# Two image buffers in turn, and other rates for the side work of a four-layer hybrid kernel

## What was changed

`x0` becomes a list of two image buffers, sample s uses `x0[s % 2]`, and `xa`, the copy of layer 0's result that ScalarE made in the in stage, is gone. The image of sample s+1 is loaded as soon as sample s-1 has ended layer 1. Both tables of rates are changed. Summed over the parts, layer 0 of the next sample gets 3 steps in the in stage (0 before), 11.7 in conv and convb (10.8), 7.2 in proj (0), 16.4 from dt to ln (about 16.8) and 10.5 in c2 (22.5). Layers 2 and 3 of the previous sample get 4 steps in the in stage (12 before), 10.8 in conv and convb (13.5), 7.2 in proj (10.2), and 11.5 in ln and c1 (none).

```diff
-L23_BESIDE = {"in": 3, "conv": 1, "convb": 0.5, "proj": 1.7, "dt": 1, "hs": 1, "wh": 0.8, "nat": 0.8, "ln": 0, "c1": 0, "c2": 0, "se": 0}
-L0_BESIDE = {"in": 0, "conv": 0.6, "convb": 0.6, "proj": 0, "dt": 0.3, "hs": 0.3, "wh": 0.4, "nat": 0.4, "ln": 0.5, "c1": 1, "c2": 0.75, "se": 0}
+L23_BESIDE = {"in": 1, "conv": 0.7, "convb": 0.5, "proj": 1.2, "dt": 1, "hs": 1.1, "wh": 0.9, "nat": 0.9, "ln": 1, "c1": 1.5, "c2": 0, "se": 0}
+L0_BESIDE = {"in": 0.75, "conv": 0.8, "convb": 0.5, "proj": 1.2, "dt": 0.35, "hs": 0.5, "wh": 0.3, "nat": 0.3, "ln": 0.6, "c1": 1, "c2": 0.35, "se": 0}
...
-        x0 = sb("x0", [C, L])
+        x0 = [sb("x0", [C, L]), sb("x1", [C, L])]
...
-        xa = sb("xa", [C, L])
...
             spread(0)
-            move(1)
-            for s in range(NB):
+            sp.wait_ge(ev["setup"], 1)
+            load(1)
+            for s in range(1, NB):
+                spread(s)
                 if s + 1 < NB:
-                    spread(s + 1)
-                if s + 2 < NB:
-                    move(s + 2)
+                    sp.wait_ge(ev["l1_out"], s)
+                    load(s + 1)
...
                 fn(junk, x, ACT.Square, bias=t[:, 1:2], accum_out=t[:, 2:3]).then_inc(ev[g + "_sq"], 1)
-                if g == "g1":
-
-                    fn(xa[:, :], x, ACT.Copy).then_inc(ev["x_moved"], 1)
...
-                if g == "g1":
-                    dve.wait_ge(ev["x_moved"], s + 1)
-                    x = xa[:, :]
...
-                v.scalar_tensor_tensor(xb[:, :], t3, tiny[0:C, 11:12], xa[:, :], mul, add).then_inc(ev["l1_out"], 1)
+                v.scalar_tensor_tensor(xb[:, :], t3, tiny[0:C, 11:12], x0[s % 2][:, :], mul, add).then_inc(ev["l1_out"], 1)
```

More of the change, by code:

```diff
@@ L103 @@
  b_tr b_x8 up up16 up8 dn dn16 fo res_out fin
- x_moved dve_a act_a dve_b act_b dve_c act_c""".split()
+ dve_a act_a dve_b act_b dve_c act_c""".split()
 OWN = {"act_a": 1, "act_b": 2, "act_c": 4, "dve_a": 8, "dve_b": 53, "dve_c": 30, "s_own": 11 * NT}
 PREPARE = 12
-L23_BESIDE = {"in": 3, "conv": 1, "convb": 0.5, "proj": 1.7, "dt": 1, "hs": 1, "wh": 0.8, "nat": 0.8, "ln": 0, "c1": 0, "c2": 0, "se": 0}
-L0_BESIDE = {"in": 0, "conv": 0.6, "convb": 0.6, "proj": 0, "dt": 0.3, "hs": 0.3, "wh": 0.4, "nat": 0.4, "ln": 0.5, "c1": 1, "c2": 0.75, "se": 0}
+L23_BESIDE = {"in": 1, "conv": 0.7, "convb": 0.5, "proj": 1.2, "dt": 1, "hs": 1.1, "wh": 0.9, "nat": 0.9, "ln": 1, "c1": 1.5, "c2": 0, "se": 0}
+L0_BESIDE = {"in": 0.75, "conv": 0.8, "convb": 0.5, "proj": 1.2, "dt": 0.35, "hs": 0.5, "wh": 0.3, "nat": 0.3, "ln": 0.6, "c1": 1, "c2": 0.35, "se": 0}
 SETUP = 16 * (len([n for n, _, _ in WEIGHTS if not n.startswith("pair")]) + len(CONSTS) - 1)
@@ L299, in load @@
             def load(s):
-                sp.dma_start(x0[:, :], x_dram[bass.ds(s, 1), :, :].rearrange("a c l -> (a c) l")).then_inc(ev["x_in"], 16)
+                sp.dma_start(x0[s % 2][:, :], x_dram[bass.ds(s, 1), :, :].rearrange("a c l -> (a c) l")).then_inc(ev["x_in"], 16)
             load(0)
@@ L313, in _ @@
                 sp.dma_start(b2r[i][:, :], w[f"r_b2_{i}"].broadcast_to([128, C])).then_inc(ev["setup_w"], 16)
-                sp.dma_start(xa[:, (i - 2) * HID:(i - 1) * HID], w[f"w_1_{i}"][:, :]).then_inc(ev["setup_w"], 16)
+                sp.dma_start(x0[1][:, (i - 2) * HID:(i - 1) * HID], w[f"w_1_{i}"][:, :]).then_inc(ev["setup_w"], 16)
                 sp.dma_start(z[0][:, (i - 2) * 3 * C:(i - 1) * 3 * C], w[f"w_2_{i}"][:, :]).then_inc(ev["setup_w"], 16)
[L317 to L321, removed]
             def pool_rows(at, *steps):
@@ L727, in layer0 @@
                 act.wait_ge(ev["x_in"], s * 16 + 16)
-                yield from group_norm("g0", s, x0[:, :], pooled[:, :], own_a)
+                yield from group_norm("g0", s, x0[s % 2][:, :], pooled[:, :], own_a)
                 for _ in range(5 + 2 + NPAIR + 1):
@@ L734, in layer1_in @@
                 own.start()
-                yield from group_norm("g1", s, x0[:, :], rows(21, 1, C), own)
+                yield from group_norm("g1", s, x0[s % 2][:, :], rows(21, 1, C), own)
                 act.wait_ge(ev["pad_zero"], s * 2 + 1)
@@ L1010, in layer0 @@
                 dve.wait_ge(ev["x_in"], s * 16 + 16)
-                yield from group_norm("g0", s, x0[:, :], p3[:, 1:1 + HW, 1:1 + HW], 1.0 / 9.0, own_a)
+                yield from group_norm("g0", s, x0[s % 2][:, :], p3[:, 1:1 + HW, 1:1 + HW], 1.0 / 9.0, own_a)
                 yield "layer0"
@@ L1039, in layer0 @@
                 for h, cs in halves:
-                    v.scalar_tensor_tensor(x0[:, cs], px[0:C, cs], col("bias0", 0, C), x0[:, cs], add, add) \
+                    v.scalar_tensor_tensor(x0[s % 2][:, cs], px[0:C, cs], col("bias0", 0, C), x0[s % 2][:, cs], add, add) \
                         .then_inc(ev["l0_out"], 1)
@@ L1061, in layer1_in @@
                 dve.wait_ge(ev["l0_out"], s * 2 + 2)
-                yield from group_norm("g1", s, x0[:, :], rows(20, 1, C), 1.0, own)
+                yield from group_norm("g1", s, x0[s % 2][:, :], rows(20, 1, C), 1.0, own)
                 yield "in"
@@ L1291, in prepare @@
                     o(v.tensor_copy(b2r[i][:, :], b8[:, 8:8 + C]))
-                    o(v.tensor_copy(w1q[i][:, :], xa[:, (i - 2) * HID:(i - 1) * HID], saturate=False))
+                    o(v.tensor_copy(w1q[i][:, :], x0[1][:, (i - 2) * HID:(i - 1) * HID], saturate=False))
                     o(v.tensor_copy(w2q[i][:, :], z[0][:, (i - 2) * 3 * C:(i - 1) * 3 * C], saturate=False))
```

## The program it belongs to

```python
# layer 0: average pool, then a bilinear form per pixel
p = avg_pool3x3(group_norm(x))                    # (1024, 96) per image
t = einsum('lc,ocd->lod', p, weight * mask)
x = x + einsum('lod,ld->lo', t, p) + bias
# layer 1: in_proj 96 -> 384 (xi, z); depthwise 3x3 + silu on xi (192)
#   four-direction scan over the pixels (B, C, dt from x_proj), LayerNorm, times z
#   c1 1x1 192 -> 384 + bn + relu; c2 depthwise 3x3 + bn + relu; c3 1x1 384 -> 96
#   squeeze and excite; x = x + t + t * s
# layers 2 and 3, on tokens (1024, 96):
t = t + (q @ k.T * 16 ** -0.5) @ v @ Wff + bff    # 6 heads, no softmax
t = t + W2(relu(W1(LN(t))))                       # fp8e5 operands, fp16 results
```

## The kernel as it stood

| | |
|---|---|
| time, median of 3 | 1288.6 us (1279.11 to 1289.98) |
| profiled execution, its time and its span | 1298.74 us, 1297.0 us |
| TensorE matmul busy | 883.1 us, 68% |
| VectorE busy | 692.9 us, 53% |
| ScalarE busy | 336.1 us, 26% |
| layer 0 pair on VectorE (line 1034) | 156 x 1256 ns |
| layer 0 pair on TensorE (line 390) | 624 x 644 ns |
| depthwise tap on VectorE (line 1052) | 160 x 1174 ns |
| granted TensorE clock over the span | 0.814 |

### One profiled run, no edit

How to read it: one execution, slowest core, us unless ns; L and a number is a source line. 1 busy time by engine, 2 the same in 40 slices (tenths; PEclk the granted TensorE clock), 3 DMA queues, 4 the chain that set the end, 5 groups by cost and what they waited for, 6 DMA issues and landing times.

```text
span 1297.0 us, 9350 instructions
## 1 busy us (share of the span) xinstructions
PE 883.1 (68%) x3243; PEld 440.6 (34%) x3243; DVE 692.9 (53%) x1207; ACT 336.1 (26%) x824; POOL 121.0 (9%) x99
## 2 busy tenths in 40 slices
PE   0087727898975449798985349798975368975455
PEld 0022303354323215254323215264323134652233
DVE  7066585024794763335794763334793752238543
ACT  0000023411103325421103325421103346212233
POOL 3000003201000015001000015001000013010000
PEclk9997967999995669799996668799996578597655
DMA  7575505212440052112450052122440000000000
GB/s 301 154 264 171 181 24 179 81 64 71 147 158 12 1 170 65 49 62 82 142 167 13 0 171 65 49 66 91 144 151 0 0 1 1 1 15 0 0 1 12
DMA packets 32190, 107.81 MB, mean 83 GB/s; under 512 B 5560, under 2 KB 6656, under 8 KB 32128
## 3 DMA queue, kind: packets, MB, share of 16 engines
q1 hardware_dynamic: 31680, 105.49, 24.9%
q10 hardware_dynamic: 448, 1.57, 0.4%
HBM read 102.33 MB, written 4.72 MB: 83 GB/s over the span
## 4 chain that ended last, share of the span: by engine, by line
PE 50%; DVE 30%; ACT 8%; issue 5%; SPq 4%; DMA 3%; POOL 0%; DVEq 0%; ACTq 0%; POOLq 0%
PE px L390 14%; DVE arena L1052 11%; DVE ring L1034 4%; PE pb L450 3%; PE pb L493 3%; DMA ring<-pool_dram 3%; SPq L308 2%; PE pa L479 2%; PE pb L494 2%; PE pc L591 2%; PE pc L616 2%; ACT arena L785 1%; PE pa L413 1%; DVE ln L992 1%; PE pb L413 1%
## 5 line engine op out<-in xcount | busy, mean ns | idle before, releaser
L390 PE MATMUL px<-ring,wsym 128*96 128x512 f32 x624 | 314.2, 644 | 123.1 <-DVE ring L1034 122.9
L1034 DVE TENSOR_TENSOR ring<-rep,ring 128x1024 f32<-128x1024 f32 x156 | 194.2, 1256 | 70.0 <-DMA ring<-pool_dram 68.1
L390 PEld LDWEIGHTS px<-ring,wsym 128*96 128x96 f32 x624 | 102.5, 173 | 299.2 <-issue 194.2
L1052 DVE SCALAR_TENSOR_TENSOR arena<-arena,cols 128x1024 f32<-128x1024 f32 (+1 forms) x160 | 187.9, 1174 | 3.2
L1092 DVE TENSOR_TENSOR arena<-pa,k_tri 128x256 f32<-128x256 f32 x64 | 27.2, 424 | 168.4 <-PE pa L479 168.4
L1371 POOL TENSOR_TENSOR arena<-arena 128x384 f32<-128x384 f32 x64 | 71.7, 1129 | 129.2 <-ACT arena L775 129.2
L450 PE MATMUL pb<-w_dt,arena 128*128 128x384 f32 x128 | 59.5, 548 | 0.0
L572 PE MATMUL pa<-arena,w_c 128*96 128x512 f32 x48 | 33.5, 836 | 35.5 <-ACT arena L851 35.5
L851 ACT ACTIVATE arena<-arena,derived 128x1024 f32<-128x1024 f32 x12 | 14.9, 1240 | 158.5 <-DVE arena L1052 158.5
L493 PE MATMUL pb<-arena 128*128 128x128 f32 (+1 forms) x256 | 50.1, 325 | 0.0
L626 PE MATMUL pc<-k_id,XN 128*96 128x128 f32 x64 | 22.5, 425 | 40.5 <-ACT XN L722 40.2
(11 more groups left out here) (228 smaller groups left out, 1285.0 us busy)
## 6 DMA issues: line engine op xcount, KB each, us to landing
ring<-pool_dram SPq DMA_DIRECT2D x156, 512.0 KB, 4.3
rep<-pool_dram SPq DMA_DIRECT2D x12, 512.0 KB, 5.1
pool_dram<-pooled SPq DMA_DIRECT2D x24, 128.0 KB, 2.4
rep<-pool_dram SPq DMA_DIRECT2D x8, 256.0 KB, 8.4
wsym<-pair_w_dram SPq DMA_DIRECT2D x3, 624.0 KB, 10.0
arena<-pair_m_dram SPq DMA_DIRECT2D x3, 624.0 KB, 10.1
arena<-pair_wt_dram SPq DMA_DIRECT2D x3, 624.0 KB, 11.2
arena<-pair_mt_dram SPq DMA_DIRECT2D x3, 624.0 KB, 12.5
```

The costliest lines, as they stand in the source:

```text
L390: last = mm(px[0:C, cs], wsym[:, t * C:(t + 1) * C], slot(n)[:, cs], start=(t == 0), stop=(t == NPAIR - 1), skip_group_check=True)
L1034: v.tensor_tensor(slot(n), row(rep, PAIRS[t][1]), slot(n), mul).then_inc(ev["pair_pp"], 1)
L1052: ins = v.scalar_tensor_tensor(img(acc), src, w, img(acc), mul, add)
```

## Measured

Change in run time: +2.8%.

The changed kernel takes 1326.6 us (median of 4, 1320.6 to 1328.0), against 1289.2 us for the kernel before on the same chips: ratio 1.0282, 95% interval 1.0231 to 1.0333. It is 37 us slower; 1273 us were predicted. In the profiled executions the spans are 1325.8 and 1297.0 us, 28.8 us apart. Executions of one kernel differ by some 3% with the clock granted to TensorE, so one profile can stand some us away from its kernel's median, as that of the kernel before does (1298.7 us).

A forecast was written before the change was run, and what follows sets the result against it. The limit was taken to change by stage: small-step chain in in, VectorE in c2, TensorE in the middle. Layer 0 loses 3 us, layers 2 and 3 give 6, halved ring wait 12: 15 us faster, 1273 us, range 1250 to 1295.

The forecast's parts named there:

- c2 loses about ten pairs, 12 us per sample: In c2, held by VectorE, about ten layer 0 pairs leave at 1.2 us each: 12 us saved in each of three samples.
- The in stage gains 8 us in samples 1 to 3: In the in stage, layers 2 and 3 fall from 12 steps to 4, saving 8 us in samples 1, 2 and 3.
- The 6 us per sample that were counted back in ln and c1: In ln and c1, which take 11 steps of layers 2 and 3, 6 us per sample are lost again.
- The ring wait costs 8 us per sample, and half of it is made up in proj: In convb, pooled to first ring slot takes 19 us, pair some 10 us later: 8 us per sample, half (12 us) regained.
- Seven pairs in proj cost 4 us: In proj, where VectorE has 9 us free, seven moved layer 0 pairs cost about 4 us per sample.
- The middle costs 2 us per sample: In the TensorE-bound middle, the one or two layer 0 pairs that land there cost 2 us per sample.
- The dropped ScalarE copy gives 1 us: Dropping the ScalarE copy saves about 1 us in each of the three samples with layer 0.
- The slower outcome: Ring wait stops conv, layers 2 and 3 stop ln: 8 us more per sample, about 1298 us; slower by over 1% 0.15.

## Afterwards

### Why the prediction was wrong

**The main cause.** The new rates put the first layer 0 pair of a sample only 3.7 to 4.3 us of VectorE work behind the pooling that feeds it, while the way through DRAM (six writes, five loads of `rep`, the ring load) takes 16.7 to 17.6 us. VectorE works in program order, so it stood still for 13.87, 13.27 and 12.35 us in convb, 39.5 us in all, with the depthwise of layer 1 behind it. With the pooling alone drawn forward, every pair left in its part, the kernel took 1274.4 instead of 1326.6 us and of those waits only 2.8 us, in sample 0, were left. About 6 of the 52 us come from the pooling's own move, out of full conv into the idle in stage.

**Taken by step:**

- *c2 loses about ten pairs, 12 us per sample.* It held: c2 with se shortened by 13.8, 14.2 and 14.4 us.
- *The in stage gains 8 us in samples 1 to 3, since a depthwise no longer waits for a step of layers 2 and 3 behind the input projection.* The size was low for in itself (11.2, 9.5 and 11.1 us), but conv then takes 3.5 to 4.6 us more. The 6 us per sample that were counted back in ln and c1 came as 3.4, 3.9 and 7.8 us. With only these rates of layers 2 and 3 changed beside the two buffers the kernel took 1258.9 us, against 1293.6 us with the buffers alone; in their profiled executions the difference is 12.6 us (spans 1279.7 and 1292.3 us). This half of the change is good, by more than the 6 us that were counted for it.
- *The ring wait costs 8 us per sample, and half of it is made up in proj.* This is the step that failed. The way through DRAM was about right: 19 us were read off, 16.7 to 17.6 measured. But the time in between was put at 10 us, and only 4.3 us of work came after pooled (in the kernel before VectorE reached the first pair of sample 1 30.9 us after pooled, 20 of them busy). And the halving did not come: when the pooling alone was drawn forward, convb with proj gave back 11.0, 13.3 and 12.3 us, all of the wait that went away, so proj had made up none of it. That convb with proj grew by only 10.3 and 9.6 us in samples 1 and 2 is the lighter load of layers 2 and 3: without the new rates of layer 0 those stages took 25.3 us in sample 1, against 33.9 us with both old tables of rates (two buffers in either). 4 us per sample were counted net, 13 were waited and lost.
- *Seven pairs in proj cost 4 us.* In sample 0, which has no layers 2 and 3 beside it, the stages convb and proj grew by 5.6 us beyond the wait of 13.87 us; ten pairs stand in these two stages now and none did before. Near the forecast. Whether the pairs cost this by standing ahead of the x_proj matmuls or by the clash with GpSimd told at the end was not tested.
- *The middle costs 2 us per sample.* This term was too small as well. dt with hs took +2.3 us in sample 0, and +17.4 and +16.6 us in samples 1 and 2, where layers 2 and 3 run beside. The rates give layer 0 18.1 steps from dt to ln, not the 16.4 told with the change (16.8 before), and they bunch them: in sample 1 eleven pairs run in dt with hs, seven before, and four in wh with nat, seven before. TensorE waited 11.7 us there for pairs in sample 1 (2.9 us before), as a step of layers 2 and 3 stood ahead of the pair's product on VectorE. With the two side lines swapped, at the same number of pairs, these waits fell to 2.3 us and the stage by 15 us in each sample, but the kernel only from 1326.6 to 1318.3 us, and its ratio to the kernel before on the same chip, 1.0318, is no better than the changed kernel's 1.0282. The effect is real in its stage and mostly given back in others.
- *The dropped ScalarE copy gives 1 us.* With the buffers alone the ratio was 1.0036 (0.9990 to 1.0083), no difference.

The slower outcome that the prediction named had two parts. The ring wait stopping the depthwise whole was the right mechanism, but at 1298 us in all it was priced too low. The chains of layers 2 and 3 stopping ln whole did not show, as ln with c1 grew by less than was counted in samples 1 and 2.

**What stays open.** By the medians, the new rates of layer 0 cost 42 us on top of the old rates of layers 2 and 3 (1293.6 to 1335.3 us) and 68 us on top of their new ones (1258.9 to 1326.6 us). In the profiled executions the two costs are alike, 45.1 and 46.1 us of span, so most of the difference between 42 and 68 us lies in the spread of the executions (1255.1 to 1283.2 us for the kernel with only the rates of layers 2 and 3 new). The wait is 41.5 us in the first case and 39.5 us in the second. dt with hs costs 14.3 us in the first and 37.5 us in the second, summed over samples 0 to 2. Why the two new tables lengthen that stage only together was not taken apart. Nor is it settled whether the new rates of layer 0 pay once the pooling is early: the medians say no (1274.4 us, against 1258.9 us with layer 0's old rates), but the ranges overlap (1248.0 to 1284.0 and 1255.1 to 1283.2 us).

### What to carry to other kernels

When work is interleaved by a fixed table, a transfer's producer and its consumer have to be moved as a pair: count the in-order work that the new table leaves between them, in us of the engine that will wait, and set it against the transfer's whole way (here 4.3 against 17.6 us). Moving work out of a full stage is worth what the rows say (12 us per sample counted here, 14 measured) only if its first input is there at the new place; here it was the preparation that had to move too. A stage that shortens is not yet time won: the swap took 30 us off two stages and moved the kernel by 8.

The Trainium skill, "DMA: Bandwidth & Descriptors", section "Rules for kernel authors", says to issue a DMA early and to wait on its semaphore late; the trace agrees, with 13.27 us of idle time where VectorE came to the wait 4.3 us after pooled, and none where it came 21.7 us after.

### What the hardware showed that was not expected

While GpSimd copies xi into its transposed order, VectorE's instructions with two tensor inputs are shown much longer, and so is the copy. In the kernel before the two 64x512 products of that stage took 1.52 us and the GpSimd copy 1.92 us, as none of them ran at the same time; in the changed kernel, with pairs running there as well (VectorE's timeline):

```profile
481.71 3.23 DVE L1062 SCALAR_TENSOR_TENSOR arena<-arena,cols 64x512 f32<-64x512 f32 x2
484.98 4.11 DVE L1022 TENSOR_TENSOR ring<-rep,ring 128x1024 f32<-128x1024 f32 x2
```

and on GpSimd:

```profile
480.72 2.89 POOL L1354 COPY arena<-arena 128x1024 f32<-128x1024 f32 x1 [71.74 <-DVE arena L1057]
485.01 3.00 POOL L1354 COPY arena<-arena 64x1024 f32<-64x1024 f32 x1 [1.40 <-DVE arena L1062]
```

Two pairs take 2.35 us in a row elsewhere, 4.11 us here. The Trainium skill, "SBUF — State Buffer", section "Who interferes with whom", says that a VectorE instruction with two inputs in SBUF contends with a GpSimd instruction that reads SBUF, and that their shared pair of ports is an exclusive lock. The trace agrees: the copy grew by 1.0 us with a pair in flight at its start, the two products behind it by 1.7 us, and the profile shows the wait as duration and not as idle time. With the 1.8 us of the two pairs that is 3.5 us of VectorE's time in proj of sample 1; how much of it lengthened the stage was not tested.
